# Ordering each token's two expert rows by block, and loading one of them before the last scatter

**Profile.** The page is one execution under the profiler, slowest core; times in us unless marked ns, Lnnn a source line. Parts: engine busy times, 40 slices in busy tenths (PEclk is TensorE's granted clock), DMA queues, the critical chain, the costliest instruction groups (busy, mean ns, idle before and its releaser), DMA issues.

```text
span 221.1 us, 3166 instructions
## 1 busy us (share of the span) xinstructions
PE 179.1 (81%) x1092; PEld 107.2 (48%) x1092; DVE 137.1 (62%) x220; ACT 58.9 (27%) x153; POOL 54.2 (25%) x77
## 2 busy tenths in 40 slices
PE   0299977777777777777889889999999999999963
PEld 0023211111111111111148775758999999999752
DVE  0699888888888888888958986871122232232213
ACT  2000000000000000000027755842447566655201
POOL 6000000000000000000300300027777777777500
PEclk9999999999999999999999999999999999999999
DMA  6999999999999999999950011006999888781143
GB/s 233 373 425 421 425 423 420 426 423 420 426 420 425 425 420 426 423 421 415 401 201 8 1 47 50 0 1 207 334 323 371 256 290 302 235 234 48 50 177 108
DMA packets 13698, 63.23 MB, mean 286 GB/s; under 512 B 2427, under 2 KB 3461, under 8 KB 8941
## 3 DMA queue, kind: packets, MB, share of 16 engines
q1 hardware_dynamic: 11398, 59.27, 68.4%
q0 software_dynamic: 1472, 3.02, 5.1%
q10 hardware_dynamic: 816, 0.79, 1.0%
HBM read 60.51 MB, written 2.56 MB: 285 GB/s over the span
## 4 chain that ended last, share of the span: by engine, by line
PE 38%; DMA 36%; DVE 13%; POOL 6%; issue 3%; ACT 1%; SPq 0%; ACTq 0%; POOLq 0%; DVEq 0%
DMA ring<-tiles_dram 30%; PE psum L828 9%; DVE ring L276 8%; PE psum L996 6%; PE psum L1007 6%; POOL y_dram L406 5%; PE psum L928 4%; PE psum L936 3%; DMA rest_tile<-rest_dram 3%; DMA y_in<-y_dram 2%; DMA y_dram<-y_rows,dst 2%; PE psum L868 2%; PE psum L862 2%; PE psum L893 1%; DVE slot_of L735 1%
## 5 line engine op out<-in xcount | busy, mean ns | idle before, releaser
L276 DVE TENSOR_TENSOR ring<-ring 128x2048 f32<-128x2048 f32 (+2 forms) x44 | 89.7, 2058 | 13.1 <-DMA ring<-tiles_dram 13.0
L828 PE MATMUL psum<-ring 128*64 128x512 f32 x312 | 76.9, 616 | 23.4 <-DVE ring L276 23.3
L828 PEld LDWEIGHTS psum<-ring 128*64 128x64 f32 x312 | 20.0, 139 | 81.0 <-DVE ring L276 54.7
L519 ACT ACTIVATE g<-psum,block_b 128x128 f32<-128x128 f32 x92 | 26.2, 368 | 23.0 <-PE psum L996 23.0
L399 POOL DMA_INDIRECT t_rows<-t_dram,src x23 | 23.7, 1032 | 27.4 <-DVE dst L767 20.7
L429 ACT ACTIVATE h_rows<-psum 128x512 f32<-128x512 f32 x1 | 0.6, 598 | 111.2 <-PE psum L828 111.2
L276 POOL TENSOR_TENSOR ring<-ring 128x512 f32<-128x512 f32 x1 | 1.7, 1712 | 103.1 <-DMA ring<-tiles_dram 103.1
L1007 PE MATMUL psum<-w,g 128*128 128x128 f32 x184 | 24.5, 276 | 0.5 <-ACT g L519 0.5
L406 POOL DMA_INDIRECT y_dram<-y_rows,dst x23 | 23.0, 1000 | 7.0 <-issue 5.8
L996 PE MATMUL psum<-tb,w 128*128 128x128 f32 x184 | 24.3, 275 | 0.0
L1007 PEld LDWEIGHTS psum<-w,g 128*128 128x128 f32 x184 | 22.6, 192 | 2.2 <-issue 1.4
(11 more groups left out here) (151 smaller groups left out, 120.6 us busy)
## 6 DMA issues: line engine op xcount, KB each, us to landing
ring<-tiles_dram SPq DMA_DIRECT2D x37, 1120.0 KB, 11.8
w<-experts_dram SPq DMA_DIRECT2D x23, 512.0 KB, 5.1
sw<-experts_dram SPq DMA_DIRECT2D x2, 512.0 KB, 12.2
ring<-tiles_dram SPq DMA_DIRECT2D x3, 256.0 KB, 10.7
ring<-tiles_dram SPq DMA_DIRECT2D x1, 608.0 KB, 10.7
ring<-tiles_dram SPq DMA_DIRECT2D x1, 512.0 KB, 11.6
t_dram<-h_rows SPq DMA_DIRECT2D x2, 256.0 KB, 2.0
y_in<-y_dram SPq DMA_DIRECT2D x2, 256.0 KB, 3.6
```

The lines of the kernel that those rows point to most:

```text
L276: return eng.tensor_tensor(w, w, m, ALU.mult)
L519: n = eng.activation(g[:, b % 2, cols], banks[b % 2][:, cols], ACT.Gelu, bias=block_b1[:, fb, b:b + 1])
L828: return eng.matmul(banks[n // 2][el * B:(el + 1) * B, :], tile[0:parts, P:W0], tile[0:parts, c:c + 512], start=start, stop=stop)
```

**Timings so far.**

| | us |
|---|---|
| time before, median of 3 runs | 223.94 (222.87 to 224.3) |
| the profiled execution's own time | 223.06 |
| its span | 221.1 |
| TensorE busy in the span | 179.1 (81%) |
| VectorE busy | 137.1 (62%) |
| ScalarE busy | 58.9 (27%) |
| GpSimd busy | 54.2 (25%) |

**Computes.**

```python
def _L0_ffn_ref(x, gate_w, gate_b, sw1, sb1, sw2, sb2, rw1, rb1, rw2, rb2):
    ...
    hs = jax.nn.gelu(jnp.einsum('td,nfd->ntf', t, sw1) + sb1[:, None, :], approximate=False)
    shared = jnp.einsum('ntf,ndf->td', hs, sw2) + sb2.sum(axis=0)
    logits = t @ gate_w.T + gate_b
    probs = jax.nn.softmax(logits, axis=-1)
    top_v, top_i = jax.lax.top_k(probs, K)
    cw = jnp.zeros_like(probs).at[jnp.arange(T)[:, None], top_i].add(top_v)
    hr = jax.nn.gelu(jnp.einsum('td,efd->etf', t, rw1) + rb1[:, None, :], approximate=False)
    oe = jnp.einsum('etf,edf->etd', hr, rw2) + rb2[:, None, :]
    routed = jnp.einsum('etd,te->td', oe, cw)
    return (shared + routed).reshape(b, s, d)
```

**Modification.** Each token's two positions are ordered: the smaller one (the lower expert) becomes pair 0, the larger one pair 1. Pairs are numbered per partition as lower tiles 0 to 7, then higher tiles 0 to 7. The last scatter has a semaphore of its own, the lower rows are loaded behind the first 22 scatters, and the higher rows, in four pieces of half the size, behind the last one. The weights of the pairs are put in the same order. Token rows are stored twice, once for each pair, with 16 spare rows in front, so that the id of a pair is at once the row to gather.

```diff
+        t_pairs = t_dram[SPARE:SPARE + PAIRS, :].rearrange("(p k t) d -> p k t d", k=TOPK, t=TILES)
...
-        def load_pairs(eng, n):
+        def load_lower(eng, q):
+            eng.dma_start(y_in[:, 4 * q:4 * q + 4, :], pairs[:, 4 * q:4 * q + 4, :]).then_inc(lower_loaded[q], 16)
+        def load_higher(eng, n):
             t0, t1 = OUT_PIECES[n]
-            eng.dma_start(y_in[:, TOPK * t0:TOPK * t1, :], pairs[:, TOPK * t0:TOPK * t1, :]).then_inc(y_loaded[n], 16)
+            eng.dma_start(y_in[:, TILES + t0:TILES + t1, :], pairs[:, TILES + t0:TILES + t1, :])\
+               .then_inc(y_loaded[n], 16)
...
-                eng.dma_start(t_dram.rearrange("(p t) d -> p t d", t=TILES)[:, HT[q], :], t_tok[:, HT[q], :])\
-                   .then_inc(t_stored[q], 16)
+                for k in range(TOPK):
+                    eng.dma_start(t_pairs[:, k, HT[q], :], t_tok[:, HT[q], :]).then_inc(t_stored[q], 16)
+                if q == 0:
+                    eng.dma_start(t_dram[0:SPARE, :].rearrange("(p t) d -> p t d", t=2), t_tok[0:SPARE // 2, 0:2, :])\
+                       .then_inc(t_stored[q], 16)
...
-            eng.wait_ge(scattered, 16 * NB)
+            eng.wait_ge(scattered, 16 * (NB - 1))
+            load_lower(eng, 0)
+            eng.wait_ge(last_scattered, 16)
             for n in (0, 2):
-                load_pairs(eng, n)
+                load_higher(eng, n)
...
-                eng.tensor_scalar(pos_slot[:, :], pos[:, :], P - 1, None, ALU.bitwise_and)
-                link(eng.tensor_scalar(pos_block[:, :], pos[:, :], 7, None, ALU.arith_shift_right))
+                for k, op in enumerate((ALU.min, ALU.max)):
+                    s = eng.tensor_tensor(pos_of[:, k * TILES:(k + 1) * TILES], pos[:, 0:TILES], pos[:, TILES:], op)
+                link(s)
+                eng.tensor_scalar(pos_slot[:, :], pos_of[:, :], P - 1, None, ALU.bitwise_and)
+                link(eng.tensor_scalar(pos_block[:, :], pos_of[:, :], 7, None, ALU.arith_shift_right))
...
-                link(eng.tensor_reduce(ids[:, :], banks[6][:, 256:256 + 2 * NBW].rearrange("p (h b) -> p b h", h=2),
-                                       AX.X, ALU.add))
-                link(eng.tensor_scalar(src2[:, :], ids[:, :], -float(TILES * TOPK), 0.0, ALU.add, ALU.max))
-                eng.tensor_scalar(src[:, :], src2[:, :], 1, None, ALU.arith_shift_right).then_inc(ids_ready, 1)
+                    eng.tensor_reduce(src[:, :], banks[6][:, 256:256 + 2 * NBW].rearrange("p (h b) -> p b h", h=2),
+                                      AX.X, ALU.add).then_inc(ids_ready, 1)
+                eng.wait_ge(ids_ready, 1)
...
+                eng.tensor_tensor(first[:, 0, :], pos[:, 0:TILES], pos[:, TILES:], ALU.is_lt)
+                link(eng.tensor_tensor(first[:, 1, :], pos[:, 0:TILES], pos[:, TILES:], ALU.is_gt))
+                for k in range(TOPK):
+                    eng.tensor_tensor(cw_part[:, 2 * k, :], cw[:, 0, :], first[:, k, :], ALU.mult)
+                    s = eng.tensor_tensor(cw_part[:, 2 * k + 1, :], cw[:, 1, :], first[:, 1 - k, :], ALU.mult)
+                link(s)
+                for k in range(TOPK):
+                    s = eng.tensor_tensor(cw_pair[:, k, :], cw_part[:, 2 * k, :], cw_part[:, 2 * k + 1, :], ALU.add)
+                s.then_inc(cw_ready, 1)
...
+            eng.wait_ge(lower_loaded[0], 16)
+            for t in range(TILES // 2):
+                s = eng.scalar_tensor_tensor(out=base[:, t, :], in0=y_in[:, t, :], scalar=cw_pair[:, 0, t:t + 1],
+                                             in1=base[:, t, :], op0=ALU.mult, op1=ALU.add)
+            link(s)
             for n in (0, 2):
...
+            eng.wait_ge(lower_loaded[1], 16)
+            for n in range(4):
+                eng.matmul(banks[5][:, n * P:(n + 1) * P], diag[:, 0, n, :], y_in[:, TILES // 2 + n, :],
+                           start=False, stop=False)
             for piece in (1, 3):
```

More of the change, by code:

```diff
@@ L41 @@
 NBW = NB + 1
+SPARE = TILES * TOPK
 WE = 2 * FF
@@ L156, in build @@
         pos = sb("pos", [P, TOPK * TILES], I32)
+        pos_of = sb("pos_of", [P, TOPK * TILES], I32)
+        first = sb("first", [P, TOPK, TILES])
+        cw_part = sb("cw_part", [P, 4, TILES])
+        cw_pair = sb("cw_pair", [P, TOPK, TILES])
         pos_slot = sb("pos_slot", [P, TOPK * TILES], I32)
@@ L165, in build @@
         block_b1 = sb("block_b1", [P, FB, NBW])
-        ids = sb("ids", [P, NBW])
-        src2 = sb("src2", [P, NBW], I32)
         src = sb("src", [P, NBW], I32)
@@ L177, in build @@
         last_b = sb("last_b", [NBIAS, P])
-        t_dram = nc.dram_tensor("t_dram", [TOK, P], F32, kind="Internal").ap()
+        t_dram = nc.dram_tensor("t_dram", [SPARE + PAIRS, P], F32, kind="Internal").ap()
         y_dram = nc.dram_tensor("y_dram", [PAIRS + NBW * P, P], F32, kind="Internal").ap()
@@ L235, in build @@
         scattered = sem("scattered")
+        last_scattered = sem("last_scattered")
+        lower_loaded = [sem("lower_loaded0"), sem("lower_loaded1")]
         tb_turned = sem("tb_turned")
@@ L285, in build @@
         pairs = y_dram[0:PAIRS, :].rearrange("(p r) d -> p r d", r=TILES * TOPK)
+        t_pairs = t_dram[SPARE:SPARE + PAIRS, :].rearrange("(p k t) d -> p k t d", k=TOPK, t=TILES)
+        T_STORES = (TOPK + 1, TOPK)
         out_tiles = out.rearrange("(t p) d -> p t d", p=P)
-        def load_pairs(eng, n):
+        def load_lower(eng, q):
+            eng.dma_start(y_in[:, 4 * q:4 * q + 4, :], pairs[:, 4 * q:4 * q + 4, :]).then_inc(lower_loaded[q], 16)
+        def load_higher(eng, n):
             t0, t1 = OUT_PIECES[n]
-            eng.dma_start(y_in[:, TOPK * t0:TOPK * t1, :], pairs[:, TOPK * t0:TOPK * t1, :]).then_inc(y_loaded[n], 16)
+            eng.dma_start(y_in[:, TILES + t0:TILES + t1, :], pairs[:, TILES + t0:TILES + t1, :])\
+               .then_inc(y_loaded[n], 16)
         @block.sync
@@ L374, in _ @@
                      allow_small_or_imprecise_dtypes=True)
-            for k in range(TOPK):
-                eng.iota(pair_id[:, k * TILES:(k + 1) * TILES, 1], [[TOPK, TILES]], base=k, channel_multiplier=0,
-                         allow_small_or_imprecise_dtypes=True)
+            eng.iota(pair_id[:, :, 1], [[1, TILES * TOPK]], base=0, channel_multiplier=0,
+                     allow_small_or_imprecise_dtypes=True)
             eng.iota(dump[:, :], [[P, NBW]], base=PAIRS + TILES * TOPK, channel_multiplier=1,
@@ L395, in _ @@
             attention_weights(eng, 1)
-            last_token, last_row = eng.to_reg(TOK - 1), eng.to_reg(PAIRS + NBW * P - 1)
+            last_token, last_row = eng.to_reg(SPARE + PAIRS - 1), eng.to_reg(PAIRS + NBW * P - 1)
             def gather(b):
@@ L408, in scatter @@
                     in_=y_rows[:, b, :], in_offset=None,
-                    bounds_check=last_row, oob_is_err=False).then_inc(scattered, 16)
+                    bounds_check=last_row, oob_is_err=False)\
+                   .then_inc(scattered if b < NB - 1 else last_scattered, 16)
             for q in range(2):
-                eng.wait_ge(t_stored[q], 16)
+                eng.wait_ge(t_stored[q], 16 * T_STORES[q])
             eng.wait_ge(ids_ready, 1)
@@ L540, in pair_diag @@
                 if n == 0:
-                    eng.wait_ge(cw_ready, 1)
-                eng.activation(diag[:, k, t, :], ident[:, :], ACT.Copy, scale=cw[:, k, TILES // 2 + t:TILES // 2 + t + 1])\
+                    eng.wait_ge(cw_ready, 2)
+                eng.activation(diag[:, k, t, :], ident[:, :], ACT.Copy, scale=cw_pair[:, k, TILES // 2 + t:TILES // 2 + t + 1])\
                    .then_inc(diag_ready, 1)
@@ L554, in _ @@
             last_gelu(FB - 1)
-            eng.wait_ge(scattered, 16 * NB)
+            eng.wait_ge(scattered, 16 * (NB - 1))
+            load_lower(eng, 1)
+            eng.wait_ge(last_scattered, 16)
             for n in (1, 3):
-                load_pairs(eng, n)
+                load_higher(eng, n)
             eng.wait_ge(base_done[1], 1)
@@ L756, in addresses @@
                 eng.wait_ge(ids_done, 1)
-                link(eng.tensor_reduce(ids[:, :], banks[6][:, 256:256 + 2 * NBW].rearrange("p (h b) -> p b h", h=2),
-                                       AX.X, ALU.add))
-                link(eng.tensor_scalar(src2[:, :], ids[:, :], -float(TILES * TOPK), 0.0, ALU.add, ALU.max))
-                eng.tensor_scalar(src[:, :], src2[:, :], 1, None, ALU.arith_shift_right).then_inc(ids_ready, 1)
+                with nc.allow_low_precision(reason="whole numbers below 4096"):
+                    eng.tensor_reduce(src[:, :], banks[6][:, 256:256 + 2 * NBW].rearrange("p (h b) -> p b h", h=2),
+                                      AX.X, ALU.add).then_inc(ids_ready, 1)
+                eng.wait_ge(ids_ready, 1)
                 link(eng.tensor_scalar(e_of[:, :], e_sum[:, :], float(NR - 1), None, ALU.min))
@@ L764, in addresses @@
                    .then_inc(block_e_ready, 1)
```

(13 more changed lines are left out.)

**Forecast.** The prediction took a serial chain at the end (last scatter, y_in loads, matmuls, copy, store) as the bound. Early bytes, 1.2 to 1.5 us, and matmuls, 0.5, made about 1.8 us together; forecast 222.2 us, range 221.2 to 223.7.

**After the run.** Faster: a run takes 0.99% less time than it did.

The changed kernel takes 221.09 us (median of 8 runs, 220.13 to 222.25) against 223.50 us for the kernel before (8 runs beside it, 222.83 to 224.30). The ratio is 0.9901, with a 95% interval of 0.9877 to 0.9926: about 2.2 us less. Ratios here compare fast runs alone, so they need not equal the quotient of two medians. The profiled execution took 220.37 us, and its span is 218.6 us, 2.5 less than before. TensorE is busy for 178.6 us, VectorE for 137.8, ScalarE for 58.9, GpSimd for 54.2: nearly what they were.

The account below looks back on a forecast made before the run.

Parts of the forecast that it names:

- the early bytes: Loads of y_in at the end: half of 1 MB goes ahead of the last scatter's landing, last piece 1.2 to 1.5 us sooner.
- the halved last matmuls: After the last loads: four matmuls instead of eight stand behind the last piece, 0.5 us less of 1.17.
- The last scatter starts at 207.37 and needs 4.33 us to land.: Start of the end chain: the landing time read from the kernel before, ahead of 4.39 us of y_in loads.
- The clock at full speed.: End of the kernel: the prediction states no clock term; its sum uses the times of the trace it read.
- The front cancels out.: Address chain before the gathers: minimum and maximum add an estimated 0.3 us, two such operations leave it; no net change.
- The doubled stores: Token rows before the first gather: 2.0 us to landing, some 12 us of slack, so no cost.
- the operations on the weights: Eight small operations in an idle stretch of VectorE, claimed to cost nothing.
- The way to the other side: End and front: early loads hinder the last scatter's landing, last piece no sooner, gathers 0.3 us later: about 224.3 us; no separate chance.

**Why the prediction came close, and on which step it failed.**

The main cause first. In the kernel before, all 1 MB of loads at the end waits for the last scatter, and that scatter mostly lands 2 us late: one of its 16 packets starts at 210.51 us, as a 16 KB fetch of TensorE's instructions ends at 210.52 (the hold). Both traces of that kernel show it (4.33 and 4.26 us to land, against 2.26 without it), and only 4 of its 76 times lie below 221.5 us. The change lets the end bear that: only half the bytes stand behind the landing, and TensorE's own work until 213.3 us hides much of the rest. With a landing as late as before, 4.32 us, the changed kernel with its higher rows made to wait took 221.57 us, against 223.10 for the kernel before beside it. That the hold is what there is to gain is shown by the kernel before with 24 unused matmuls in front, which move the fetch from 209.65 to 206.84 us: the landing is 2.26 us and the time 221.05 us against 223.92, with the loads ordered as before (of these 2.9 us the spans of the two traces, both at full clock, show 1.9). The changed kernel, beside it on one chip, took 221.25. In its own two traces the scatter was not held either, and landed in 2.27 us.

*The forecast.* It was 222.2 us, 1.7 less than before, of which 1.2 to 1.5 from the early bytes and 0.5 from the halved last matmuls. Measured were 221.09 us, and a ratio of 0.9901, about 2.2 us. That the two lie so close is in part luck: the sum was too large for a late landing and left out the hold and the clock, as the next steps show.

*"The last scatter starts at 207.37 and needs 4.33 us to land."* This is the step that failed. The prediction read one trace's landing as what a scatter costs and left it the same after the change. It is 2.3 us when nothing is held (2.26 and 2.27 us in the traces with 24 matmuls and of the changed kernel) and 3.9 to 4.3 us when one packet, or its count, is held. Slices of 0.125 us show the one straggling packet of the kernel before; slices of 0.55 us show it only as 7 GB/s between zeros.

*The early bytes bring 1.2 to 1.5 us and the matmuls 0.5, 1.8 together.* The mechanism was right; the first term was too large. It can be read where the landing is as late as before: in the changed kernel with the higher rows held back the copy starts at 216.30 us instead of 217.75, which is 1.45 us. Of these 0.14 is the scatter's own, as it landed at 211.56 us and not at 211.70. Counted from the landing, the last piece was ready 0.87 us sooner (3.99 us against 4.86), not 1.2 to 1.5; why the halved bytes saved no more is not shown. From there to the copy it took 0.75 us instead of 1.19, so the 0.5 of the matmuls came. Where nothing is held the change is worth less, since TensorE is the bound: spans of 218.6 us for the changed kernel and 219.2 for the kernel before with 24 unused matmuls, and medians of 221.25 and 221.05 us. The early bytes and the hold are therefore two ways to the same 2 us, and they do not add up.

*The clock at full speed.* The sum has no term for the clock, since the trace that it read was at full clock. In the second trace of the kernel before TensorE waited 2.43 us for the loads, the granted clock of the stretch from 216 to 220 us was 0.70, and the last matmuls took 2.09 us instead of 1.17. Of the 68 runs of the kernel before that were measured beside the experiments, 27 have a mean granted clock below 0.993 and a median of 223.97 us; the other 41 have 222.75. All twelve runs of the changed kernel lie at 0.995 or above. So part of the 2.2 us is probably a lower clock that the change avoids; how large a part is not shown, as the clocks of the eight runs of the kernel before in the main comparison are not on record.

*The lower rows loaded late undo it.* With all loads behind the last scatter, and all else as in the change, two sets of runs gave 223.67 and 223.53 us, level with the kernel before beside them (ratios 1.0008 and 0.9967). So of all the parts of the change only the early load counts. Loading the same rows early into a scratch tile, and once more behind the scatter, gave 223.82 us (ratio 1.0031): it is the bytes taken off the wait that help, not the traffic.

*The front cancels out.* Right. The first gather starts at 147.75 us instead of 147.88; the two operations of minimum and maximum took 0.25 us and the two that left saved as much. The doubled stores land after 2.7 us instead of 2.0, more than ten microseconds before the first gather, and the operations on the weights ended at 150.83 us, before VectorE's next work at 154.3.

*The way to the other side*, early loads that get in the way of the last scatter, was wrong: it landed in 2.27 us with 512 KB of loads behind it.

*What stays open.* Both traces of the changed kernel show no hold, but the fetch did not move away: it starts at 209.06 and 209.49 us, and the scatter's last data packet had started before it, at 209.01 and 209.11. These two executions took 220.37 and 220.33 us, the second and third lowest of twelve; the nine above them, 220.82 to 222.25, lie about where the kernel with the higher rows held back does (220.96 to 222.33). So many of them may have been held. The kernels with the same instructions on TensorE but late loads were held in all three traces, and only 4 of their 20 times with lower rows late lie below 221.5 us; with unused early loads none of 10 does. The trace with the higher rows held back has the hold too, so the early loads do not rule it out; the 221.57 us of that kernel, whose higher rows wait until about 211.5 us in every execution, show about what it costs. How often it happens in the changed kernel was not counted.

**What to carry to other kernels.**

The wait for the last scatter was a wait for the slowest of its packets: one that started 1.4 us after the fifteenth made a landing of 2.26 us one of 4.33. So before the time of a DMA is taken as a price, look at the single packets, or at two traces, and ask what else ran on the DMA queues just then. When the last step of a kernel hangs on one small transfer, take off that wait everything that does not need it: with a landing of 4.32 us the changed kernel, its higher rows held back, had a span of 219.7 us, against 221.1 for the kernel before with 4.33. And test the reason for a gain with an edit that moves only the instructions: here 24 unused matmuls won 1.9 us of span (219.2 us against 221.1), about as much as the change, and 40 of them put the last scatter off by 2.3 us.

**What the runs showed of the hardware.**

**In six traces one packet of the last scatter started as an instruction fetch ended.** Single packets, with the fetch (16,384 bytes) and the last late packet of the scatter:

```
kernel                       fetch starts, took    late packet starts
before                       209.647  0.876        210.510 (4,096 bytes)
before, second trace         209.615  1.465        211.066 (4,096 bytes)
lower rows late              208.997  1.465        210.448 (4,096 bytes)
early traffic into scratch   208.973  1.215        210.174 (4,096 bytes)
higher rows held back        208.958  1.409        210.354 (4,096 bytes)
lower rows late, again       208.981  0.952        209.919 (4 bytes, the count)
```

In each the late packet starts 13 or 14 ns before the fetch ends (209.647 + 0.876 is 210.523). That close a tie, six times, is read here as the packet having waited for the fetch; the traces do not name the DMA engine, so that both were on one is not shown. The first row leaves a question: the other 15 packets had all started by 209.08 us, 0.56 us before that fetch is recorded, and what kept the late one from starting in between is not shown. The fetch is taken for one of TensorE's, since 24 matmuls more in its stream moved it from 209.65 to 206.84 us, and the landing fell from 4.33 to 2.26 us. Read so, the price of that fetch of 16,384 bytes fell on another queue's transfer, about 2 us of the chain. In the two traces of the changed kernel a fetch starts at 209.06 and 209.49 us as well, and the landings took 2.28 and 2.27 us.

**In two traces the clock was lower after TensorE's last wait.** With the lower rows late TensorE idles for 2.69 us, from 213.3 to 215.99 us. Stretches of the first trace of that kernel, and below it of the second (stretch, length, busy us and instructions of each engine, granted clock, DMA share, GB/s):

```profile
212.00:216.00 4.00, 1.31 (x13) 1.15 (x11) 0.38 (x2) 0.00 (x0) 0.00 (x0) 1.00 0.72 209
216.00:220.00 4.00, 2.92 (x16) 2.62 (x16) 1.90 (x7) 0.60 (x1) 0.00 (x0) 0.61 0.39 118
```

```profile
212.00:216.00 4.00, 1.65 (x16) 1.49 (x15) 0.82 (x4) 0.00 (x0) 0.00 (x0) 1.00 0.80 247
216.00:220.00 4.00, 1.60 (x15) 1.41 (x13) 1.46 (x6) 0.60 (x1) 0.00 (x0) 1.00 0.46 137
```

In the first the mean granted clock is 0.61 from 216 us on (0.50 from 216.95 to 220 us), and the sixteen last matmuls took 2.95 us in the chain; in the second they took 2.04 at full clock, behind an idle time of 2.35 us. The times of the two executions are 224.17 and 222.83 us. The second trace of the kernel before shows the fall too, behind an idle time of 2.43 us; the first, behind 2.07 us, does not (that the idle time brings the fall is not shown):

```profile
216.00:220.00 4.00, 3.21 (x16) 2.75 (x16) 2.37 (x8) 0.35 (x1) 0.00 (x0) 0.70 0.36 116
```

```profile
216.00:220.00 4.00, 1.66 (x13) 1.28 (x11) 1.46 (x5) 0.60 (x1) 0.00 (x0) 1.00 0.39 113
```

The two traces of the changed kernel leave TensorE no such gap before its last matmul, and their granted clock from 212 to 216 us is 1.00.
